# Perceiver block, first cross-attention: context rows rounded one step sooner, first moved chunk rounded between two exponentials, four zero products ahead of the first weighing

## The chip, the core and the metric

The kernel runs on one core of a Trainium2 chip. The metric is the device time of one execution in microseconds (us). The engines are TensorE (PE in the profile: matrix products; PEld: its weight loads), VectorE (DVE), ScalarE (ACT), GpSimd (POOL) and SyncE (SP), which here issues all transfers. Each engine takes its instructions in the order in which they are written and waits at semaphores; nothing else orders them.

## What is computed

Six layers run one after the other on x, 2 batches of 128 rows of 128 numbers, each added to x after a layer norm: a cross-attention, a latent attention, a mixture of 8 experts, a sparse cross-attention, a self-attention and a mixture of 16 experts. The change lies in the first alone:

```python
q = x1 @ Wq                      # x1: (2, 128, 128), 16 heads of 64
k, v = jnp.split(x2 @ Wkv, 2, axis=-1)       # x2: context, (2, 2048, 128)
attn = softmax(einsum('bhid,bhjd->bhij', q, k) * SCALE)
out = einsum('bhij,bhjd->bhid', attn, v)
x = x + out @ Wo + bo
```

## The kernel before

**Two moved matrices.** The keys' weights are multiplied into the queries (`make_q`, `make_qk`), so that a head's scores are one product of 128 queries with the 2048 raw context columns, and its weighted sum is a product of the 2048 probabilities with the raw context rows; the values' weights come after it (`project_v`). Every fp32 operand is split into a rounded part (hi, made by a copy on ACT) and the rest (lo, a subtraction on DVE or POOL), and a product is three products: hi·hi, lo·hi, hi·lo (lines 613 to 615 for scores, 635 to 637 for weighings).

**The software pipeline.** 32 (batch, head) pairs are 32 steps, each in two halves of 1024 keys. In a step, PE makes the two halves' scores (`scores(step, 0)` and `scores(step, 1)`, in a ring of three PSUM slots), DVE takes their maxima (`half_max`), ACT the exponentials (`exp_half`), DVE transposes 32x32 squares of them (`square`, written in place in y_sq), and SP moves them for a pair of heads to z_sq with 16 transfers (line 500), so that keys lie on the partitions. The moved pair comes back in four chunks m of 1024 columns: ACT rounds one (`d_round(m)`: dT_hi), POOL takes the rest (`rest`, line 386: dT_lo), and PE weighs the context rows with it (`weigh(m)`). Weighing runs LAG = 6 steps behind the scores: `weigh(0)` is the first, in step 6, between `scores(6, 0)` and `scores(6, 1)`. In the first steps PE, ACT and DVE also make the remaining queries and keys' products (`make_q`, `make_qk`, `copy_q`, `copy_qk`, `qk_rest`).

**The waits that matter.** `scores` of half q waits until the exponential of half q - 2 is done, so `scores(6, 0)` waits for `exp_half(4, 1)` and `scores(6, 1)` for `exp_half(5, 0)`. `weigh(0)` waits for the rest of chunk 0, and for the rests of the context rows (split_lo). The rows of batch 0 are split in four pieces g: `split_n(0, g)` on ACT (line 1019: ctx_hi), then on POOL (line 1279: ctx_lo). ACT's order is the loop over steps: rounding of chunks, the copies for queries and keys, the two exponentials of the step, and then in steps 1 to 4 a piece of the context rows. `d_round(0)` and `d_round(1)` come at the head of step 5. `d_round` waits until all 16 transfers of its pair have landed. POOL's order is four pieces of context rows, then `xb` (x plus a bias row) and `neg_nbias` behind a wait for the small loads (lines 1283 to 1285), then the rests of the chunks. `keep_warm(bank, count)` gives PE products of zeros (128x256) into a PSUM bank that is not in use; it stands at the kernel's start and in later layers.

Of the kernel before, what the change touches and what calls it, by code (L numbers as in the profile page):

```python
# [97 lines left out]
def build(nc, ins, out):  # L98
    with ExitStack() as ctx:
# [453 lines left out]
        def _(pe):  # L553
# [22 lines left out]
            def make_q(i):  # L576

                if i:
                    pe.wait_ge(load["wqk1"], 32)
                    pe.wait_ge(qk_lo_done, 2 * i - 1)  # L580
                else:
                    pe.wait_ge(load["wq"], 16)
                for t in range(2):
                    last = mm(q_bank(i)[:, t * T:(t + 1) * T], wq0[:, (2 * i + t) * P:(2 * i + t + 1) * P], xnT[:],
                              start=True, stop=True)
                last.then_inc(q0_psum, 1)
# [101 lines left out]
            for step in range(NHS):  # L688
                if step < H and step % 2 == 0:
                    pe.wait_ge(qk_lo_done, step // 2 + 1)  # L690
                w = step - LAG
                scores(step, 0)
                if step in (0, 1, 3, 4):
                    make_qk((1, 2, 0, 5, 6)[step])
                if step == 2:
                    make_q(2)
                if w >= 0:
                    weigh(2 * w)
                scores(step, 1)
                if step in (1, 2, 4):  # L700
                    make_qk((0, 3, 4, 0, 7)[step])
                if step in (0, 3):
                    make_q(1 if step == 0 else 3)
                if w >= 2 and w % 2 == 0:
                    project_v(w // 2 - 1)
                if w >= 0:
                    weigh(2 * w + 1)
# [309 lines left out]
        def _(act):  # L1017
# [55 lines left out]
            def exp_half(hs, p):  # L1073

                pr = hs // 2
                act.wait_ge(maxed, hs + 1)
                if hs % 2 == 0 and pr >= 2:
                    act.wait_ge(spread[pr % 2][p], 128 * (pr // 2))
                out_t, keys = y_half(hs, p), slot(2 * hs + p)
                if pr == NPR - 1:  # L1080
                    out_t = y_sq[:, pr % 2, :, :, :].rearrange("p c h n -> p (c h n)")
                    out_t = out_t[:, hs % 2 * CTX:(hs % 2 + 1) * CTX].rearrange("p (k c i) -> p c k i", k=NBLK, c=4)
                    out_t, keys = out_t[:, 2 * p:2 * p + 2], keys.rearrange("p c (k i) -> p c k i", k=NBLK)
                nc.scalar.activation(out_t, keys, ACT.Exp, bias=nmax[:, hs % 2:hs % 2 + 1], scale=SCALE0,  # L1084
                                     accum_out=rowsum[:, hs, p:p + 1]).then_inc(exped, 1)
# [13 lines left out]
            for step in range(NHS + LAG):  # L1099
                w = step - LAG  # L1100
                ahead = 2 * (w + 1)
                if w >= 2 and w % 2 == 0:
                    copy_u(w // 2 - 1)
                for m in (ahead, ahead + 1):
                    if 0 <= m < ND:
                        d_round(m)
                    elif ND <= m < NCH:
                        e_round(m)
                if step in (0, 1, 3, 4):
                    copy_qk((1, 2, 0, 5, 6)[step])  # L1110
                if step == 2:
                    copy_q(2)
                if step in (1, 2, 4):
                    copy_qk((0, 3, 4, 0, 7)[step])
                if step in (0, 3):
                    copy_q(1 if step == 0 else 3)
                if step < NHS:
                    exp_half(step, 0)
                    exp_half(step, 1)
                if 1 <= step <= CH:  # L1120
                    split_n(0, step - 1)
                if LAG <= step < LAG + CH:
                    split_T(1, step - LAG)
                if H + 1 <= step <= H + CH:
                    split_n(1, step - H - 1)
# [145 lines left out]
        @block.gpsimd  # L1271
        def _(pool):
            nc.gpsimd.memset(zeros[:], 0.0).then_inc(warm, 1)

            def split_n(b, g):

                hi_t, lo_t, src = ctx_part(b, g)
                pool.wait_ge(split_hi, CH * b + g + 1)
                nc.gpsimd.tensor_tensor(lo_t, src, hi_t, ALU.subtract).then_inc(split_lo, 1)

            for g in range(CH):
                split_n(0, g)
            pool.wait_ge(load["small"], 16 * N_SMALL)
            nc.gpsimd.tensor_tensor(xb[:], x[:], bc(bias_rows[:, 0:D], 1, B), ALU.add).then_inc(xb_done, 1)
            nc.gpsimd.tensor_scalar(neg_nbias[:], nbias[:], -1.0, None, ALU.mult).then_inc(zeroed, 1)

            for m in range(ND):
                if m in ON_DVE:
                    continue
                pool.wait_ge(d_hi, m + 1)  # L1290
                rest(nc.gpsimd, m).then_inc(d_lo, 1)
                step = m // 2 + LAG - 1
                if m % 2 and step in (LAG + 1, LAG + 3, LAG + 5, LAG + 7):
                    c = (step - LAG - 1) // 2
                    hi_t, lo_t, src = ctxT_part(1, c)
                    pool.wait_ge(splitT_hi, CH + c + 1)
                    nc.gpsimd.tensor_tensor(lo_t, src, hi_t, ALU.subtract).then_inc(splitT_pool, 1)
                if m % 2 and H + 2 <= step < H + 2 + CH:
                    split_n(1, step - H - 2)

            pool.wait_ge(turned, 4)
            pool.wait_ge(*rest_done(ND - 2))
            nc.gpsimd.memset(vx[:, :, :, DC:DC + 1], 1.0)
            nc.gpsimd.memset(vx[:, :, :, DC + 1:HR], 0.0).then_inc(zeroed, 1)
            nc.gpsimd.memset(qbd_m[:], 0.0).then_inc(zeroed, 1)
            pool.wait_ge(o_psum, NPR)
            nc.gpsimd.memset(v1[:, :, :, DA:DA + 1], 1.0).then_inc(zeroed, 1)

            pool.wait_ge(kc_read, 1)
            nc.gpsimd.tensor_tensor(kr[:], kr[:], bc(ropek[:], 1, 4), ALU.add).then_inc(kr_done, 1)  # L1310
            pool.wait_ge(kr_done, 1)

            pool.wait_ge(q_terms, 1)
            pool.wait_ge(zeroed, 4)
            for b in range(B):
                place_q(nc.gpsimd, b, 3).then_inc(qbd_m_pool, 1)
                pool.wait_ge(qbd_m_pool, b + 1)

            for i in range(2 * B):
                pool.wait_ge(ms_exp, i + 1)  # L1320
                part = pm[:, i // 2, 2 * (i % 2):2 * (i % 2) + 2, :, :].rearrange("p g j s -> p (g j) s")
                nc.gpsimd.affine_select(out=part, in_=part, compare_op=ALU.is_ge, fill=0.0, base=0,
                                        pattern=[[0, 8], [1, S]], channel_multiplier=-1).then_inc(ms_masked, 1)

            items = [item for gap in FILL for item in gap]
            for n, (kind, i) in enumerate(items):
                if kind == "k":
                    cols = slice(i * 512, (i + 1) * 512)
                    pool.wait_ge(kv_act, n + 1)
                    nc.gpsimd.tensor_tensor(k1_lo[:, cols], k1_raw[:, cols], k1_hi[:, cols],  # L1330
                                            ALU.subtract).then_inc(k1_split, 1)


            pool.wait_ge(q1s_done, 2)
            pool.wait_ge(keep_done, 1)
            for c in range(COMBOS):
                if c + 1 < COMBOS:
                    spread_q(nc.gpsimd, c + 1).then_inc(qbd_pool, 1)
                pool.wait_ge(relu_done, c + 1)
                heads = w_first[:].rearrange("p (h n) -> p h n", h=4)  # L1340
                nc.gpsimd.tensor_tensor(heads, heads, bc(keep[:, c // 4, :], 1, 4), ALU.mult).then_inc(kept, 1)  # L1341
                pool.wait_ge(kept, c + 1)
                if c:
                    pool.wait_ge(pv1_done, UNITS * c)
                nc.gpsimd.tensor_tensor(p_first[:], w_first[:], w_first[:], ALU.mult).then_inc(sq_pool, 1)

            for e in range(E1 + 1):
                pool.wait_ge(y1_scaled, e + 1)
                if e:
                    pool.wait_ge(y1_pool, e)  # L1350
                nc.gpsimd.tensor_tensor(x[:, 1, :], x[:, 1, :], y_scaled[:, e % 3, :], ALU.add).then_inc(y1_pool, 1)  # L1351
# [401 lines left out]
```

## Time and profile before

| | us |
|---|---|
| time before, median of 3 runs (450.06 to 452.09) | 450.44 |
| the profiled execution's own time | 450.48 |
| its span, first to last instruction | 448.8 |
| PE busy (share of the span) | 409.2 (91%) |
| DVE busy | 333.8 (74%) |
| ACT busy | 272.2 (61%) |
| POOL busy | 223.8 (50%) |

The table is to be read from the top: a span nearly as long as the time, and one engine that is busy for nine tenths of it. Such a total doesn't say what an edit in one stage is worth; that is read from the instructions around it.

### The profile page before, as it was taken

What the parts mean: (1) busy time and instruction counts of PE and PEld (TensorE: products, weight loads), DVE (VectorE), ACT (ScalarE), POOL (GpSimd) and SP (SyncE); (2) the same over time, 40 slices, a digit from 0 to 9 for tenths busy, and PEclk for the clock granted to TensorE, in tenths of its full rate; (3) what the DMA queues carried; (4) which work ended last, traced back from release to release, by engine and by line L of the source; (5) the groups of instructions that cost most, each with busy time, mean ns of one, the idle gap of its engine ahead of it and who ended that gap; (6) DMA issues with size and microseconds to landing.
All of it is one profiled execution on the core that took longest, in us unless ns stands there. A gap on an engine that the chain in (4) does not pass through costs nothing.

```text
span 448.8 us, 8235 instructions
## 1 busy us (share of the span) xinstructions
PE 409.2 (91%) x3214; PEld 338.2 (75%) x3214; DVE 333.8 (74%) x518; ACT 272.2 (61%) x398; POOL 223.8 (50%) x134
## 2 busy tenths in 40 slices
PE   8997799999989999998999886999799999976996
PEld 6765699999978999998987345664567888854795
DVE  4799688888888889875634847505899999953764
ACT  3477588777877777776622463210189999953244
POOL 0022889998789988774502473000056655500024
PEclk9999899999999999999999996999999999998999
DMA  6958767879998787877950000899950000010000
GB/s 204 259 157 197 180 148 161 197 177 210 212 207 194 160 182 160 198 172 200 428 216 0 1 1 0 183 210 197 229 231 1 4 1 3 3 32 0 0 2 12
DMA packets 19510, 59.81 MB, mean 133 GB/s; under 512 B 5904, under 2 KB 7696, under 8 KB 18064
## 3 DMA queue, kind: packets, MB, share of 16 engines
q1 hardware_dynamic: 19472, 59.30, 53.7%
q8 instruction: 25, 0.41, 0.4%
q14 instruction: 13, 0.11, 0.1%
HBM read 19.30 MB, written 0.13 MB: 43 GB/s over the span
## 4 chain that ended last, share of the span: by engine, by line
PE 55%; DVE 16%; SPq 8%; issue 7%; DMA 6%; ACT 5%; POOL 2%; POOLq 0%; ACTq 0%; DVEq 0%
PE ps L635 6%; SPq L533 6%; PE ps L637 6%; PE ps L636 6%; PE ps L613 5%; PE ps L614 5%; PE ps L615 5%; DMA kstack<-k_lo 4%; PE ps L990 3%; PE ps L896 3%; PE ps L917 3%; DVE w_ring L1570 3%; DVE max L1416 3%; DVE y_sq L1406 2%; PE ps L802 2%
## 5 line engine op out<-in xcount | busy, mean ns | idle before, releaser
L386 POOL TENSOR_TENSOR dT_lo<-z_sq,dT_hi 128x1024 fp32r<-128x1024 f32 x56 | 133.1, 2402 | 27.6 <-ACT dT_hi L1019 27.5
L1084 ACT ACTIVATE y_sq<-ps,nmax 128x1024 f32<-128x1024 f32 x64 | 70.8, 1113 | 40.7 <-DVE nmax L1445 38.5
L1416 DVE TENSOR_REDUCE max<-ps 128x1 f32<-128x1024 f32 x64 | 78.0, 1218 | 22.4 <-PE ps L615 22.3
L635 PE MATMUL ps<-dT_hi,ctx_hi 128*128 128x256 f32 x256 | 74.6, 291 | 5.2 <-POOL dT_lo L386 5.2
L1406 DVE STREAM_TRANSPOSE y_sq<-y_sq 128x1024 f32<-128x1024 f32 x60 | 74.1, 1234 | 0.0
L637 PE MATMUL ps<-dT_hi,ctx_lo 128*128 128x256 f32 x256 | 72.9, 285 | 0.0
L636 PE MATMUL ps<-dT_lo,ctx_hi 128*128 128x256 f32 x256 | 72.7, 284 | 0.0
L1570 DVE SCALAR_TENSOR_TENSOR w_ring<-ps,neg_nbias,cap 128x1024 f32<-128x1024 f32 x56 | 67.6, 1277 | 3.2 <-PE ps L896 3.2
L1019 ACT ACTIVATE dT_hi<-z_sq 128x1024 fp32r<-128x1024 f32 x60 | 61.5, 1059 | 4.3 <-PE ps L637 4.2
L1223 ACT ACTIVATE p_ring<-w_ring,nbias_sb 128x1024 f32<-128x1024 f32 x56 | 62.2, 1145 | 1.5 <-DVE w_ring L1570 0.8
L635 PEld LDWEIGHTS ps<-dT_hi,ctx_hi 128*128 128x128 f32 x256 | 49.2, 192 | 8.3 <-issue 5.7
L613 PE MATMUL ps<-ctxT_hi,qk_hi 128*128 128x512 f32 x128 | 52.7, 411 | 3.0 <-ACT y_sq L1084 2.7
L614 PE MATMUL ps<-ctxT_hi,qk_lo 128*128 128x512 f32 x128 | 50.7, 396 | 0.0
L636 PEld LDWEIGHTS ps<-dT_lo,ctx_hi 128*128 128x128 f32 x256 | 49.3, 193 | 1.4
L615 PE MATMUL ps<-ctxT_lo,qk_hi 128*128 128x512 f32 x128 | 50.2, 392 | 0.0
L637 PEld LDWEIGHTS ps<-dT_hi,ctx_lo 128*128 128x128 f32 x256 | 49.2, 192 | 0.0
L896 PE MATMUL ps<-qbd,kstack 128*128 128x256 f32 x256 | 39.5, 296 | 3.2 <-DMA kstack<-k_lo 2.5
L896 PEld LDWEIGHTS ps<-qbd,kstack 128*128 128x128 f32 x256 | 32.6, 190 | 10.7 <-issue 4.6
L917 PE MATMUL ps<-p_ring,v 128*9 128x128 f32 x896 | 30.9, 273 | 2.4 <-ACT p_ring L1223 2.1
L1341 POOL TENSOR_TENSOR w_first<-w_first,keep 128x1024 f32<-128x1024 f32 x8 | 19.2, 2400 | 25.4 <-ACT w_first L1203 25.4
L613 PEld LDWEIGHTS ps<-ctxT_hi,qk_hi 128*128 128x128 f32 x128 | 24.5, 192 | 8.3 <-ACT y_sq L1084 4.3
L1351 POOL TENSOR_TENSOR x<-x,y_scaled 128x128 f32<-128x128 f32 x17 | 7.7, 456 | 45.3 <-ACT y_scaled L1255 43.9
(210 smaller groups left out, 653.1 us busy)
## 6 DMA issues: line engine op xcount, KB each, us to landing
z_sq<-y_sq SPq DMA_DIRECT2D x240, 128.0 KB, 2.4
w_sb<-in_w SPq DMA_DIRECT2D x2, 2048.0 KB, 15.5
kstack<-k_hi SPq DMA_DIRECT2D x8, 512.0 KB, 10.7
kstack<-k_lo SPq DMA_DIRECT2D x8, 512.0 KB, 12.1
ctx_raw<-in_ctx_nat SPq DMA_DIRECT2D x8, 256.0 KB, 8.2
ctxT_raw<-in_ctx_t SPq DMA_DIRECT2D x1, 2048.0 KB, 8.9
wg_sb<-in_wg SPq DMA_DIRECT2D x1, 1088.0 KB, 13.9
wu_sb<-in_wu SPq DMA_DIRECT2D x1, 1088.0 KB, 17.2
```

Of the source, the lines that this page charges most:

```text
L386: return engine.tensor_tensor(d_ring(dT_lo, m), z_chunk(m), d_ring(dT_hi, m), ALU.subtract)
L613: mm(acc, qk_hi[:, h, b, :], hi_t, start=True, stop=False)
L614: mm(acc, qk_lo[:, h, b, :], hi_t, start=False, stop=False)
L615: last = mm(acc, qk_hi[:, h, b, :], lo_t, start=False, stop=True)
L635: mm(acc, hi[:, k, :], dT_hi[m % 3][:, cols], start=(k == 0), stop=False)
L636: mm(acc, hi[:, k, :], dT_lo[m % 3][:, cols], start=False, stop=False)
L637: last = mm(acc, lo[:, k, :], dT_hi[m % 3][:, cols], start=False, stop=(k == NBLK - 1))
L896: last = mm(dst, kstack[:, g, at:at + P], qbd[:, b, g, 2 * a:2 * a + 2, :], start=True, stop=True)
L1084: nc.scalar.activation(out_t, keys, ACT.Exp, bias=nmax[:, hs % 2:hs % 2 + 1], scale=SCALE0, accum_out=rowsum[:, hs, p:p + 1]).then_inc(exp ...
L1406: v.transpose(y_half(hs, p), y_half(hs, p)).then_inc(squared, 1)
L1416: return v.tensor_reduce(max2[:, 2 * (hs % 2) + p:2 * (hs % 2) + p + 1], slot(2 * hs + p), AX.XY, ALU.max)
L1570: v.scalar_tensor_tensor(w_ring[:, (at - 1) % 3, :].rearrange("p (h n) -> p h n", h=4), ps[:, bank:bank + 2, :].rearrange("p a (h n) -> p ...
```

## The change

Four edits in the first cross-attention. On ACT the four pieces of context rows are split in steps 0 to 3 and no longer in steps 1 to 4. `d_round(0)` moves from the head of step 5 to step 4, between its two exponentials; `d_round(1)` stays. On POOL, `xb` and `neg_nbias`, with their wait for the small loads, move from behind the fourth piece to behind the second. On PE, ahead of `weigh(0)` and behind `scores(6, 0)`, a wait for the last keys' rest (`qk_lo_done`, which `weigh(0)` had anyway) and four zero products into bank 7 are added.

```diff
@@ TensorE, loop over steps
                 if step == 2:
                     make_q(2)
+                if w == 0:
+                    pe.wait_ge(qk_lo_done, H // 2)
+                    keep_warm(7, 4)
                 if w >= 0:
                     weigh(2 * w)
                 scores(step, 1)
@@ ScalarE, loop over steps
                 for m in (ahead, ahead + 1):
-                    if 0 <= m < ND:
+                    if 0 < m < ND:
                         d_round(m)
@@
                 if step < NHS:
                     exp_half(step, 0)
+                    if step == LAG - 2:
+                        d_round(0)
                     exp_half(step, 1)
-                if 1 <= step <= CH:
-                    split_n(0, step - 1)
+                if step < CH:
+                    split_n(0, step)
@@ GpSimd
             for g in range(CH):
                 split_n(0, g)
-            pool.wait_ge(load["small"], 16 * N_SMALL)
-            nc.gpsimd.tensor_tensor(xb[:], x[:], bc(bias_rows[:, 0:D], 1, B), ALU.add).then_inc(xb_done, 1)
-            nc.gpsimd.tensor_scalar(neg_nbias[:], nbias[:], -1.0, None, ALU.mult).then_inc(zeroed, 1)
+                if g == 1:
+                    pool.wait_ge(load["small"], 16 * N_SMALL)
+                    nc.gpsimd.tensor_tensor(xb[:], x[:], bc(bias_rows[:, 0:D], 1, B), ALU.add).then_inc(xb_done, 1)
+                    nc.gpsimd.tensor_scalar(neg_nbias[:], nbias[:], -1.0, None, ALU.mult).then_inc(zeroed, 1)
```

## Rows read from the trace of the kernel before

**Rows 1.** Waits of PE, 50 to 220 us: engine line, releaser, us in total, times, longest.
```profile
PE ps L635 <- POOL dT_lo L386: 2.0, 2, 1.3
```

**Rows 2.** Chain that ended last, in order of time: start us, us, engine, tile, line.
```profile
14.67 0.86 PE ps L596 x4
...
43.25 1.30 POOL ctx_lo L1279
44.55 0.68 POOL xb L1284
45.41 2.32 POOL dT_lo L386
```

**Rows 3.** Timeline of PE: start us, us, line, operation, tiles, count, idle before.
```profile
41.61 0.50 PE L613 MATMUL ps<-ctxT_hi,qk_hi 128*128 128x512 f32 x1 [1.53 <-ACT y_sq L1084]
...
43.12 0.39 PE L613 MATMUL ps<-ctxT_hi,qk_hi 128*128 128x512 f32 x1
...
47.87 0.36 PE L635 MATMUL ps<-dT_hi,ctx_hi 128*128 128x256 f32 x1 [3.20 <-POOL dT_lo L386]
...
52.30 0.28 PE L635 MATMUL ps<-dT_hi,ctx_hi 128*128 128x256 f32 x1
...
53.72 0.40 PE L613 MATMUL ps<-ctxT_hi,qk_hi 128*128 128x512 f32 x1
...
55.11 0.28 PE L635 MATMUL ps<-dT_hi,ctx_hi 128*128 128x256 f32 x1
```

**Rows 4.** Stretches: length; busy PE, PEld, DVE, ACT, POOL; granted clock; DMA share, GB/s.
```profile
27.00:36.00 9.00, 8.21 (x34) 6.10 (x34) 8.93 (x12) 5.61 (x10) 2.02 (x2) 1.00 0.74 167
...
47.00:48.00 1.00, 0.13 (x1) 0.17 (x2) 1.00 (x2) 1.00 (x3) 1.00 (x2) 1.00 0.88 205
...
49.00:50.00 1.00, 1.00 (x6) 1.00 (x6) 0.09 (x1) 0.00 (x0) 1.00 (x1) 0.50 0.61 127
```

**Rows 5.** Timeline of ACT, steps 0 to 6.
```profile
20.66 0.59 ACT L1019 ACTIVATE qk_hi<-ps 128x512 fp32r<-128x512 f32 x1
...
37.10 0.63 ACT L1019 ACTIVATE ctx_hi<-ctx_raw 128x512 fp32r<-128x512 f32 x1
...
40.35 1.11 ACT L1084 ACTIVATE y_sq<-ps,nmax 128x1024 f32<-128x1024 f32 x1 [1.03 <-DVE nmax L1445]
...
42.54 0.62 ACT L1019 ACTIVATE ctx_hi<-ctx_raw 128x512 fp32r<-128x512 f32 x1
43.06 2.00 ACT L1019 ACTIVATE dT_hi<-z_sq 128x1024 fp32r<-128x1024 f32 x2
45.72 1.11 ACT L1084 ACTIVATE y_sq<-ps,nmax 128x1024 f32<-128x1024 f32 x1 [0.65 <-DVE nmax L1445]
```

**Rows 6.** Timeline of DVE: a keys' rest in step 1, square(5, 0) in step 6.
```profile
21.51 0.65 DVE L1395 TENSOR_TENSOR qk_lo<-ps,qk_hi 128x512 fp32r<-128x512 f32 x1
...
47.87 1.23 DVE L1406 STREAM_TRANSPOSE y_sq<-y_sq 128x1024 f32<-128x1024 f32 x1
```

**Rows 7.** Tile ctx_raw, 0 to 45 us: durations ns, first and last start; landing.
```profile
L459 SPq DMA_DIRECT2D ctx_raw<-in_ctx_nat x4: 667/707/1135, 5.5 to 8.2; - x4
...
DMA to landing us min/median/max: 10.3/10.7/11.9
```

**Rows 8.** Line 500, 27 to 38 us: the 16 transfers of pair 0.
```profile
L500 SPq DMA_DIRECT2D z_sq<-y_sq x16: 586/594/655, 27.6 to 37.2; - x16
...
DMA to landing us min/median/max: 2.3/2.5/2.9
```

**Rows 9.** Timeline of SP: issue of the last small load.
```profile
16.98 0.44 SPq L459 DMA_DIRECT2D nbias_sb<-in_nbias  x1
```

**Rows 10.** DMA issues, 0 to 75 us: KB each, median us from issue to landing.
```profile
nbias_sb<-in_nbias SPq DMA_DIRECT2D x1, 0.5 KB, 7.0
```

**Rows 11.** Stretches as in rows 4, of later layers.
```profile
399.00:403.00 4.00, 1.95 (x14) 1.43 (x15) 1.34 (x6) 0.66 (x2) 0.00 (x0) 1.00 0.01 4
403.00:406.00 3.00, 3.00 (x10) 2.38 (x10) 2.48 (x14) 0.00 (x0) 0.00 (x0) 0.53 0.00 0
```

## The prediction

> **What bounds the kernel now.** Two things have to be read: which engine sets the pace of the long loop, and what breaks its pace. First the waits of TensorE in the steady part of the loop. In the 170 us from 50 to 220 us its largest wait is for the rests of moved chunks, 2.0 us in two pieces [rows 1]. TensorE is the bound there, and whatever comes ahead of that part moves the end one for one, as long as the others keep up.
>
> Second, the chain that ended last, around the one place where TensorE breaks off: the first weighing. The links are serial work of GpSimd: the last piece of context rows, 1.30 us from 43.25, then xb, then the rest of chunk 0, 2.32 us from 45.41 [rows 2]. TensorE's own timeline shows the price: `weigh(0)` starts at 47.87 after 3.20 us of idle time, and `weigh(1)` starts at 52.30 [rows 3]. In between lie one weighing and one half's scores, which at full pace take 1.42 us (52.30 to 53.72) and 1.39 us (53.72 to 55.11), 2.81 together [rows 3]. Here they took 52.30 - 47.87 = 4.43 us.
>
> The stretches of time say why: the granted clock is 1.00 until 48 us and 0.50 from 49 to 50 [rows 4], so 2.4 GHz and then 1.2 GHz, after TensorE had been nearly idle. The clock's fall costs 4.43 - 2.81 = 1.6 us. The break thus costs 3.2 + 1.6 = 4.8 us. Ahead of it VectorE sets the pace: busy for 8.93 of the 9 us from 27 to 36 [rows 4].
>
> **ScalarE, step 0.** A piece of context rows now stands behind the exponentials of step 0, ahead of the copy of keys' products at 20.66. Such a piece holds ScalarE 0.52 us (42.54 to 43.06) [rows 5]. So that copy (0.59 us) runs from 21.18 to 21.77, and VectorE's rest of it, which started at 21.51 without a gap, starts at about 21.8 [rows 6]: 0.3 us later. As VectorE has no slack from there to step 6, everything behind it comes 0.3 us later. Bounds: nothing, if a gap somewhere swallows it, and 0.5 us, the whole piece. I take 0.3, which follows link by link. In steps 1 to 3 a piece stands where one stood. Those four pieces' subtractions on GpSimd run when it would have been idle (their waits for ScalarE were the only thing ahead of them).
>
> The piece needs its rows landed. The four transfers were issued from 5.5 to 8.2 us and take 10.3 to 11.9 [rows 7], so they are there by 8.2 + 11.9 = 20.1 at the latest, 0.6 us ahead of 20.66. No wait.
>
> **ScalarE, steps 4 and 5.** The first exponential of step 4 started at 40.35, two of them held ScalarE to 42.54, then a piece of rows to 43.06, then two roundings of chunks, 2.00 us [rows 5]. Now: first exponential 40.65 (with the 0.3), `d_round(0)` at 40.65 + 1.10 = 41.75, second exponential at 42.75, `d_round(1)` at 43.85 to 44.9. The exponentials of step 5 wait for the maximum as before: 45.72 + 0.3 = 46.02, and ScalarE is free by then. `d_round(0)` waits for the 16 transfers of pair 0. The last was issued at 37.2 and they take at most 2.9 us [rows 8]: 40.1, with the delay 40.4, against 41.75.
>
> **GpSimd.** xb and its wait now stand behind the second piece, at about 28. The last of the small loads is issued at 16.98 [rows 9] and takes 7.0 us [rows 10], so it landed by 24; no wait, and nobody waits for xb here. The fourth piece is rounded in step 3 where the third stood, 37.10 [rows 5] + 0.3, reaches GpSimd at about 38 and is done by 39.5. What was 2.16 us of serial work (43.25 to 45.41) [rows 2] is gone from the front of chunk 0. The rest of chunk 0 starts when its rounding ends, 41.75 + 1.05 + 0.1 = 42.9, ends at 42.9 + 2.32 = 45.2, and TensorE could weigh at 45.4 (the step from 47.73 to 47.87). It had been 47.87.
>
> **What is late next.** Now TensorE itself. `scores(6, 0)` waits for the second exponential of step 4, which `d_round(0)` pushed back by 1.0. From start of an exponential to the scores that it releases lie 1.26 us (40.35 [rows 5] to 41.61 [rows 3]), so `scores(6, 0)` starts at 42.75 + 1.26 = 44.01 where it started at 43.12, and takes 1.51 us after a gap (41.61 to 43.12) [rows 3]: 45.52. The rest of chunk 0 is ready just ahead of that, so the wait of `weigh(0)` is gone to nothing.
>
> The zero products stand in this same path. Four 128x256 products in fp32 took 0.86 us [rows 2], so `weigh(0)` starts at 46.38 and ends at 47.80. Their added wait, for the last keys' rest, ended about 43.5 and is hidden by the scores. Next, `scores(6, 1)` needs the first exponential of step 5: 46.02 + 1.26 = 47.28, so it would have waited to 47.28 had the zeros not been there. Without them: weigh(0) from 45.52 to 46.94, scores from 47.28 with 1.51 to 48.79. With them: 47.80 + 1.39 = 49.19. The zeros cost 0.4 us by this sum and nothing more, and buy a TensorE that is busy without a break from 44.0.
>
> **The sum.** `weigh(1)` starts at 49.19 where it started at 52.30: a gain of 3.1 us. Chunk 1 is ready at 47.7 (GpSimd from 45.2, 2.4 us), in time. Chunk 2 is rounded behind step 5's exponentials, from 46.02 + 2.19 = 48.21 to 49.26; its rest is ready at about 51.85, and `weigh(2)` comes at 49.19 + 2.81 = 52.00. Tight, but in time; a miss costs some 0.1. From there the old order holds with every start 3.1 us sooner, since all later transfers are released by the work and not by a date. 450.48 - 3.1 = 447.4. The profiled execution lies 0.04 from the median of the runs, 450.44, so the same number stands for both. Bounds: delay of step 0 nothing (3.4 gained, 447.1); zeros that cost nothing as well (3.8, 446.7); delay 0.5 and a late chunk 2 (2.7, 447.8).
>
> **Rival 1: the clock falls all the same.** In the new order TensorE is idle from 40.4 to 41.9 and again from 43.4 to 44.0, so of 3.6 us it works 1.5. In a later layer, from 399 to 403, it works 1.95 us of 4, in small pieces, and the clock is 0.53 in the stretch behind it [rows 11]. So such a thin stretch can be enough. Against it: the first of these idle times, 1.53 us ahead of 41.61 [rows 3], was there before and the clock stayed at 1.00, and the new gap behind it is only 0.6. Its price is that of before, 1.6 us, all on the path: 449.0. The Trainium skill (TensorE: Matmul & The Clock Gate, section "What's actually happening") holds that the throttled state is the default, released by activity, and that the watching runs freely beside the kernel, so that its moment differs from run to run. By it some executions would show 449.0 and others 447.4; this trace, with one execution, can't tell.
>
> **Rival 2: VectorE takes over.** `square(5, 0)` started at 47.87 [rows 6], so now at 48.2, and holds VectorE for 1.15 us, to 49.3. The maximum of `scores(6, 1)`, which ends at about 49.3, follows without a gap; then 1.25 us to the bias, the exponential at 50.9, and `scores(7, 1)` released at 52.2, against TensorE's arrival at 52.00 + 1.42 = 53.4. The margin is 1.2 us. If the early steps cost VectorE and ScalarE together 2 us more than I worked out, weighing would be held by 0.8 to 1.5 us: about 448.6.
>
> **Rival 3: slower.** The first piece of context rows stalls ScalarE in step 0. Every microsecond for which the rows land after 20.66 is a microsecond for the copy behind it, VectorE and the whole front. The gain is used up when they land 3.1 us late, at 23.8, and the kernel is slower by 0.5% from 26.0 (2.25 us more). Priced at 6 us late: 447.4 + 6 = 453.4. For it: much else is queued behind the same issue. Against it: 20.1 at the latest by the rows [rows 7], and the changed order issues nothing ahead of these transfers.
>
> **Rival 4: the change doesn't do what it says.** If the wait moved elsewhere wholly (say, chunk 1 or 2 late by as much), the time would be 450.4. The roundings' times above leave no room for more than a few tenths.
>
> **How the numbers follow.** Forecast, clock holds: 0.70, 446.7 to 447.9. Rival 1: 0.16, at 449.0. Rival 2: 0.06, at 448.6. Rival 3: 0.03. Rival 4: 0.05. The range reaches from 446.6 to 449.1. About 0.5% is what a measurement of this kernel can tell from no change, that is 448.2 here. Faster by more than that: the forecast and a little of rival 2, 0.72. Within it: 0.25. Slower: 0.03.
>
> **What would show it.** Right: `weigh(0)` near 46.4 with four zero products and no gap ahead of it, `weigh(1)` near 49.2, the granted clock 1.00 from 44 to 52, `scores(6, 0)` near 44.0 behind the second exponential of step 4, and the whole of step 1 behind 21.5 later by 0.3. Wrong: a clock of 0.5 near 46 to 50 (rival 1), a gap on ScalarE ahead of the first piece of context rows in step 0 (rival 3), idle time ahead of `weigh(1)` or `weigh(2)` with GpSimd as releaser, or a wait of ScalarE for pair 0's transfers at 41.75.

## The result, and the profile after

The changed kernel takes 448.39 us (median of 14 runs, 447.0 to 450.45) against 450.63 us before (14 runs, 447.97 to 452.09). The ratio is 0.9956, with an interval of 0.9938 to 0.9974: faster by 0.44%, or 2.0 us by the ratio. Forecast were 447.4 us, 3.1 us less than before, and a chance of 0.72 that it would be faster by over 0.5%. The direction held; two thirds of the size came. A gain of 0.44% is less than the 0.5% of the forecast, so what came is the case that had a chance of 0.25. 448.39 us lies inside the stated range (446.6 to 449.1), but above the bounds of the sum itself (446.7 to 447.9): it is inside only because the range was widened for rivals.

The profiled execution took 447.62 us. Its page begins:

```profile
span 445.9 us, 8251 instructions
...
PE 408.6 (92%) x3222; PEld 338.5 (76%) x3222; DVE 333.9 (75%) x518; ACT 272.1 (61%) x398; POOL 223.9 (50%) x134
```

TensorE has 3222 product instructions in it, eight more than the 3214 of before, for an edit that adds four products. The reason stands below.

The span is 2.9 us shorter, but not all of that is the change. The first exponential starts at 17.96 us here and at 18.47 in before's execution, where nothing ahead of it had been edited; another execution of the kernel before has it at 17.96 too. So executions are compared below by **G, the time from the start of the first exponential to the start of `weigh(2)`**, from where on TensorE sets the pace up to a wait near 130 us. Before, G is 55.11 [rows 3] - 18.47 = 36.64 us.

ScalarE's timeline after, from the first exponential to the second of step 4:

```profile
17.96 1.11 ACT L1087 ACTIVATE y_sq<-ps,nmax 128x1024 f32<-128x1024 f32 x1
...
20.15 0.63 ACT L1022 ACTIVATE ctx_hi<-ctx_raw 128x512 fp32r<-128x512 f32 x1
20.67 0.59 ACT L1022 ACTIVATE qk_hi<-ps 128x512 fp32r<-128x512 f32 x1
...
40.17 1.11 ACT L1087 ACTIVATE y_sq<-ps,nmax 128x1024 f32<-128x1024 f32 x1 [1.03 <-DVE nmax L1451]
...
41.27 1.05 ACT L1022 ACTIVATE dT_hi<-z_sq 128x1024 fp32r<-128x1024 f32 x1
42.22 1.10 ACT L1087 ACTIVATE y_sq<-ps,nmax 128x1024 f32<-128x1024 f32 x1
```

The first piece of context rows runs at 20.15 with no wait ahead of it, and the copy behind it starts 0.52 later. The first chunk's rounding lies between the exponentials of step 4, again with no wait. VectorE's rest and GpSimd's pieces, in their timelines:

```profile
21.30 0.69 DVE L1401 TENSOR_TENSOR qk_lo<-ps,qk_hi 128x512 fp32r<-128x512 f32 x1 [0.23 <-ACT qk_hi L1022]
```

```profile
27.54 0.74 POOL L1290 TENSOR_TENSOR xb<-x,bias_rows 128x256 f32<-128x256 f32 x1
...
37.62 1.28 POOL L1284 TENSOR_TENSOR ctx_lo<-ctx_raw,ctx_hi 128x512 fp32r<-128x512 f32 x1 [4.68 <-ACT ctx_hi L1022]
42.40 4.72 POOL L386 TENSOR_TENSOR dT_lo<-z_sq,dT_hi 128x1024 fp32r<-128x1024 f32 x2 [3.49 <-ACT dT_hi L1022]
```

Counted from the first exponential, the rest starts at 3.34 us, against 3.04 before [rows 6]: the 0.3 us of delay. GpSimd now waits 3.49 us for chunk 0 instead of holding it up [rows 2]. TensorE's timeline, and below it the stretches of time around the first weighing:

```profile
43.56 0.47 PE L613 MATMUL ps<-ctxT_hi,qk_hi 128*128 128x512 f32 x1 [0.46 <-ACT y_sq L1087]
...
45.01 1.89 PE L568 MATMUL ps<-zeros 128*128 128x256 f32 x8
46.54 0.47 PE L635 MATMUL ps<-dT_hi,ctx_hi 128*128 128x256 f32 x1
...
49.55 0.28 PE L635 MATMUL ps<-dT_hi,ctx_hi 128*128 128x256 f32 x1
...
52.37 0.28 PE L635 MATMUL ps<-dT_hi,ctx_hi 128*128 128x256 f32 x1
```

```profile
44.00:45.00 1.00, 1.00 (x6) 0.81 (x5) 1.00 (x2) 0.36 (x1) 1.00 (x2) 1.00 0.86 197
...
47.00:48.00 1.00, 1.00 (x11) 1.00 (x10) 1.00 (x2) 1.00 (x3) 0.12 (x1) 1.00 1.02 234
48.00:49.00 1.00, 1.00 (x7) 0.87 (x6) 0.91 (x1) 1.00 (x2) 0.14 (x1) 1.00 0.91 209
49.00:50.00 1.00, 1.00 (x8) 0.87 (x7) 0.25 (x1) 0.73 (x1) 1.00 (x1) 1.00 0.35 74
```

The 3.20 us of idle time are gone (0.46 us stand ahead of `scores(6, 0)` instead), and the clock is 1.00 where it had been 0.50 [rows 4]. G is 52.37 - 17.96 = 34.41 us, 2.23 less than before. The zero products are listed x8 and hold TensorE until `weigh(0)`. In the steady part nothing has changed, as the waits of TensorE from 50 to 220 us show beside [rows 1]:

```profile
PE ps L635 <- POOL dT_lo L386: 1.9, 2, 1.2
```

### The profile page after: what moved, and what is told of

It is laid out like the page before. It is cut to its first block, busy times and chain, and to the rows that moved or that the text cites. A ratio compares the mean times of both kernels' runs of the same rounds, so it can differ in the third digit from the quotient of the medians.

```text
span 445.9 us, 8251 instructions
## 1 busy us (share of the span) xinstructions
PE 408.6 (92%) x3222; PEld 338.5 (76%) x3222; DVE 333.9 (75%) x518; ACT 272.1 (61%) x398; POOL 223.9 (50%) x134
## 4 chain that ended last, share of the span: by engine, by line
PE 56%; DVE 14%; SPq 8%; issue 7%; DMA 6%; ACT 6%; POOL 1%; POOLq 0%; ACTq 0%; DVEq 0%
SPq L533 6%; PE ps L635 6%; PE ps L637 6%; PE ps L636 6%; PE ps L613 5%; PE ps L614 5%; PE ps L615 5%; DMA kstack<-k_lo 4%; PE ps L993 3%; PE ps L899 3%; PE ps L920 3%; DVE w_ring L1576 3%; DVE max L1422 3%; DVE y_sq L1412 2%; PE ps L568 2%
## 5 line engine op out<-in xcount | busy, mean ns | idle before, releaser
L899 PE MATMUL ps<-qbd,kstack 128*128 128x256 f32 x256 | 40.6, 304 | 2.0 <-DMA kstack<-k_lo 1.8
L899 PEld LDWEIGHTS ps<-qbd,kstack 128*128 128x128 f32 x256 | 34.0, 198 | 9.2 <-issue 4.3
L421 POOL TENSOR_TENSOR qbd<-q1s,headsel_sb 128x512 fp32r<-128x512 f32 x7 | 7.3, 1040 | 46.5 <-DVE q1s L1560 46.5
```

Of the source, the lines that this page charges most:

```text
L899: last = mm(dst, kstack[:, g, at:at + P], qbd[:, b, g, 2 * a:2 * a + 2, :], start=True, stop=True)
```

## The experiments

The table gives each kernel's G from its profile, with the G that was expected, then the time from the first exponential to the weighing near 130 us that ends TensorE's longest later wait, the granted clock around the first weighings (44 to 52 us), and the timed ratio to the kernel before. Each row is one profiled execution. The timings alone, with intervals of some 0.3% to either side (1.3 us), could not part most neighbours.

| kernel | G expected, us | G, us | to the weighing near 130 us, us | clock | median us (runs) | ratio, interval |
|---|---|---|---|---|---|---|
| before | | 36.64 | 114.12 | 0.5 for a while | 450.63 (14) | 1 |
| before, once more | 36.6 | 37.89 | 115.11 | 0.5 for longer | 453.58 (1) | |
| changed | | 34.41 | 111.76 | 1.00 | 448.39 (14) | 0.9956, 0.9938 to 0.9974 |
| changed, no zeros | 33.4 | 33.45 | 110.97 | 1.00 | 447.57 (12) | 0.9942, 0.9913 to 0.9971 |
| changed, no zeros, once more | 33.4 | 33.46 | 110.77 | 1.00 | 446.23 (1) | |
| changed, two zeros | 33.5 | 33.58 | 111.05 | 1.00 | 447.94 (9) | 0.9932, 0.9903 to 0.9961 |
| changed, eight zeros | 36.2 | 36.17 | 113.89 | 1.00 | 450.81 (10) | 0.9986, 0.9952 to 1.002 |
| before + zeros | 35.0 | 35.12 | 112.24 | 1.00 | 448.73 (12) | 0.9956, 0.9934 to 0.9977 |
| before + rows sooner | 33.6 | 33.75 | 111.64 | 1.00 | 447.26 (10) | 0.9906, 0.9874 to 0.9937 |
| before + chunk 0 between exponentials | 37.6 | 37.33 | 115.27 | 0.5 for a while | 452.54 (10) | 1.0046, 1.0007 to 1.0085 |
| before + xb sooner | 35.8 or 34.2 | 35.79 | 113.02 | 0.5 for a while | 448.89 (10) | 0.995, 0.9917 to 0.9983 |
| changed, no zeros, first piece in a gap | 33.1 | 33.12 | 110.92 | 1.00 | 446.6 (6) | 0.9917, 0.9888 to 0.9946 |
| the same again | 33.1 | 33.12 | 111.02 | 1.00 | 447.81 (9) | 0.9916, 0.9885 to 0.9947 |
| before + rows sooner, first piece in a gap | 33.4 | 33.43 | 110.93 | 1.00 | 447.56 (11) | 0.9926, 0.9898 to 0.9954 |

**How far a step of G counts.** The steps of G stay as they are until TensorE's wait near 130 us, for the rest of a chunk. There ScalarE had waited for a transfer of moved squares, and so the rest was late. Two kernels of the table that differ by 0.33 in G, without zeros and the same with the first piece in a gap, in ScalarE's and TensorE's timelines (without zeros first):

```profile
123.99 1.12 ACT L1086 ACTIVATE y_sq<-ps,nmax 128x1024 f32<-128x1024 f32 x1 [2.17 <-DMA z_sq<-y_sq]
...
129.26 0.36 PE L635 MATMUL ps<-dT_hi,ctx_hi 128*128 128x256 f32 x1 [1.28 <-POOL dT_lo L386]
```

```profile
123.76 1.12 ACT L1086 ACTIVATE y_sq<-ps,nmax 128x1024 f32<-128x1024 f32 x1 [2.48 <-DMA z_sq<-y_sq]
...
129.00 0.35 PE L635 MATMUL ps<-dT_hi,ctx_hi 128*128 128x256 f32 x1 [1.57 <-POOL dT_lo L386]
```

The exponential starts 105.70 us after the first one in the first kernel (123.99 - 18.29) and 105.68 in the second (123.76 - 18.08), so the 0.3 us is gone in a longer wait. Steps of 0.8 us and more are still seen behind it, with up to 0.5 us more or less than in G; steps of 0.3 us are not, as two executions of one kernel differ by 0.1 to 0.2 there. Why those transfers come when they do was not followed.

### The zero products

```diff
                 if w == 0:
                     pe.wait_ge(qk_lo_done, H // 2)
-                    keep_warm(7, 4)
```

> The changed kernel without the four zero products; the wait for the last keys' rest stays. I measure G, the time from the start of the first exponential to the start of weigh(2): 55.11 - 18.47 = 36.64 us before, 52.37 - 17.96 = 34.41 changed. Theory: the zero products are eight instructions of 0.22 us, 1.75 us on TensorE's path, and were costed at half. Without them weigh(0) starts when scores(6, 0) end, about 27.3 us after the first exponential instead of 28.6; scores(6, 1) then wait for the first exponential of step 5 and weigh(2) for the rest of chunk 2, so G is about 33.4, 1.0 less than changed, and the time about 447.4 against 448.4, with a granted clock of 1.00 from 44 to 50 us. Rival (the zeros hold the clock up): the clock falls to 0.5 behind the thin stretch, G is 35.0 and the time 449.0.

TensorE's timeline without zeros:

```profile
43.90 0.47 PE L613 MATMUL ps<-ctxT_hi,qk_hi 128*128 128x512 f32 x1 [0.47 <-ACT y_sq L1086]
...
45.36 0.28 PE L635 MATMUL ps<-dT_hi,ctx_hi 128*128 128x256 f32 x1
...
47.13 0.50 PE L613 MATMUL ps<-ctxT_hi,qk_hi 128*128 128x512 f32 x1 [0.18 <-ACT y_sq L1086]
...
48.62 0.28 PE L635 MATMUL ps<-dT_hi,ctx_hi 128*128 128x256 f32 x1
...
51.74 0.36 PE L635 MATMUL ps<-dT_hi,ctx_hi 128*128 128x256 f32 x1
```

Its stretches of time:

```profile
46.00:47.00 1.00, 0.95 (x8) 0.74 (x7) 1.00 (x2) 1.00 (x3) 1.00 (x1) 1.00 1.04 234
...
48.00:49.00 1.00, 1.00 (x8) 0.87 (x7) 1.00 (x2) 1.00 (x3) 0.00 (x0) 1.00 0.93 209
```

Its first exponential starts at 18.29, so G is 33.45, 0.96 less than changed. `weigh(0)` follows the scores with no gap, the scores behind it wait 0.18 us for an exponential, and the clock stays at 1.00 in every stretch from 40 to 53 us. In the two executions profiled, the zeros hold up nothing that would have fallen. By the timing, 447.57 against 448.39, the two can't be told apart, as their intervals overlap.

The same with two and with eight zero products: `keep_warm(7, 2)` and `keep_warm(7, 8)`.

> The changed kernel with two zero products (four instructions) in place of four, which is what the prediction had costed. Theory: TensorE's path is shorter by 0.87 us, G is 33.5 and the time 447.5; all idle time ahead of weigh(0) is still nothing. Rival (the zeros must fill the whole stretch for the clock): a clock of 0.5 somewhere from 44 to 50 us, G 34.5 to 35.

> The changed kernel with eight zero products (sixteen instructions) in place of four. Theory: every zero product lies on TensorE's path, 0.44 us each, so G is 34.41 + 1.75 = 36.2 and the time 1.7 us above the changed kernel's, about 450.2. Rival (the path is GpSimd's or ScalarE's and hides them): G stays near 34.4.

Eight zero products appear as sixteen instructions in TensorE's timeline:

```profile
45.28 3.61 PE L568 MATMUL ps<-zeros 128*128 128x256 f32 x16
...
54.37 0.28 PE L635 MATMUL ps<-dT_hi,ctx_hi 128*128 128x256 f32 x1
```

G is 54.37 - 18.20 = 36.17, 1.76 above changed for four more products, so a zero product costs 0.44 us here. From four to two the gain is 0.83 (34.41 to 33.58), and from two to none only 0.13: there the path has passed to the exponentials and to the rest of chunk 2.

### The zero products where TensorE is idle

The kernel before, with the three added lines of the change on TensorE and nothing else.

> The kernel before with the zero products alone, behind scores(6, 0). There they lie in 3.2 us of idle time, 1.75 us of them, and cost nothing on the path. Theory: the clock is held at 1.00, the idle time ahead of weigh(0) falls from 3.2 to 1.5 us with weigh(0) at the same place, and weigh(0) with scores(6, 1) take 2.81 instead of 4.43 us: G 35.0, time 449.0. Rival (idle time alone doesn't set the clock, or its fall comes elsewhere): G stays 36.6, time 450.6.

TensorE's timeline, and the stretches while the clock had been at 0.5 before [rows 4]:

```profile
44.14 1.89 PE L568 MATMUL ps<-zeros 128*128 128x256 f32 x8
...
47.52 0.36 PE L635 MATMUL ps<-dT_hi,ctx_hi 128*128 128x256 f32 x1 [1.49 <-POOL dT_lo L386]
```

```profile
48.00:49.00 1.00, 1.00 (x10) 1.00 (x10) 0.73 (x1) 0.61 (x1) 1.00 (x1) 1.00 0.95 213
49.00:50.00 1.00, 1.00 (x7) 0.82 (x6) 0.00 (x0) 0.69 (x1) 1.00 (x2) 1.00 0.38 82
```

`weigh(0)` starts 29.41 us after the first exponential, as before (47.87 - 18.47 = 29.40), after 1.49 us of idle time instead of 3.20. The weighing and the scores behind it take 2.89 us instead of 4.43. So in this place the same four products cost nothing and give back 1.5 us of clock. The rest of the change made them needless: it leaves no such idle time.

### The three moves, one at a time

```diff
-                if 1 <= step <= CH:
-                    split_n(0, step - 1)
+                if step < CH:
+                    split_n(0, step)
```

> The kernel before with one edit: the four pieces of context rows split in steps 0 to 3. G is the time from the first exponential to weigh(2), 36.64 us before and 34.41 changed. Theory: the last piece no longer stands ahead of the first two roundings, and the last subtraction and xb are off the path of chunk 0. Rounding of chunk 0 at 42.5 + 0.3, its rest from 44.0 to 46.3, weigh(0) at 46.4 instead of 47.9 on the scale of before. The idle time is 1.5 us, the clock holds, G 33.6 and the time 447.7. Rival (each of the edits is needed): the clock falls all the same, G 35.2 and the time 449.2.

TensorE's timeline of that kernel, and below it two of its stretches:

```profile
46.20 0.36 PE L635 MATMUL ps<-dT_hi,ctx_hi 128*128 128x256 f32 x1 [1.55 <-POOL dT_lo L386]
...
51.90 0.28 PE L635 MATMUL ps<-dT_hi,ctx_hi 128*128 128x256 f32 x1
```

```profile
46.00:47.00 1.00, 0.81 (x7) 0.84 (x8) 1.00 (x2) 1.00 (x3) 1.00 (x2) 1.00 0.93 205
47.00:48.00 1.00, 1.00 (x10) 0.96 (x9) 1.00 (x2) 1.00 (x3) 1.00 (x1) 1.00 0.87 201
```

The idle time is 1.55 us, and the clock stays at 1.00. This edit alone has a smaller G (51.90 - 18.15 = 33.75) than the whole change (34.41), and a ratio of 0.9906. Of that lead little is left behind the wait near 130 us (111.64 against 111.76): the edit alone is worth about as much as all four. xb, which it leaves behind the fourth piece, has become harmless, as that piece is done at 39.1 us:

```profile
37.82 1.28 POOL L1279 TENSOR_TENSOR ctx_lo<-ctx_raw,ctx_hi 128x512 fp32r<-128x512 f32 x1 [4.69 <-ACT ctx_hi L1019]
39.06 0.74 POOL L1284 TENSOR_TENSOR xb<-x,bias_rows 128x256 f32<-128x256 f32 x1
...
43.70 4.71 POOL L386 TENSOR_TENSOR dT_lo<-z_sq,dT_hi 128x1024 fp32r<-128x1024 f32 x2 [3.71 <-ACT dT_hi L1019]
```

Above is GpSimd's timeline of that kernel. Next, `d_round(0)` between the exponentials of step 4, alone:

> The kernel before with one edit: the first chunk rounded between the two exponentials of step 4. Theory: the chunk isn't what is late, GpSimd is. The last piece of context rows is rounded 1.0 us later, so its subtraction, xb and the rest of chunk 0 come 1.0 us later: weigh(0) at 48.9 on the scale of before, 1.0 later, the clock falls as before, G 37.6 and the time 451.5, slower than before. Rival (the earlier rounding helps by itself): G below 36.6.

GpSimd's timeline shows what happens to the order:

```profile
43.92 1.29 POOL L1281 TENSOR_TENSOR ctx_lo<-ctx_raw,ctx_hi 128x512 fp32r<-128x512 f32 x1 [5.11 <-ACT ctx_hi L1019]
45.18 0.72 POOL L1286 TENSOR_TENSOR xb<-x,bias_rows 128x256 f32<-128x256 f32 x1
...
46.05 4.66 POOL L386 TENSOR_TENSOR dT_lo<-z_sq,dT_hi 128x1024 fp32r<-128x1024 f32 x2
```

The chunk is rounded sooner, the last piece of rows later, and the chunk's rest waits behind that piece: on the scale of the first exponential (18.20 in this execution) it starts 0.93 later than before. G is 0.69 higher and the kernel slower, by 0.46% with an interval clear of one. The edit hurts alone. It was expected to cost 1.0; `weigh(0)` does come 0.94 later, but weighing and scores took 4.17 us instead of 4.43 at the reduced clock.

Last, xb and neg_nbias behind the second piece, alone:

> The kernel before with one edit: xb and neg_nbias behind the second piece on GpSimd. Theory: 0.86 us (44.55 to 45.41) leave the chain, weigh(0) comes 0.9 sooner, after 2.3 us of idle time. If the clock falls as before, G is 35.8 and the time 449.7; if 2.3 us of idle time don't let it fall, G is 34.2 and the time 448.1. Rival (xb is hidden behind the rounding): G 36.6.

The stretches of that kernel show which of the two it was:

```profile
46.00:48.00 2.00, 1.24 (x10) 1.27 (x11) 2.00 (x3) 2.00 (x5) 2.00 (x2) 1.00 0.89 205
48.00:50.00 2.00, 2.00 (x8) 1.71 (x7) 0.84 (x1) 1.77 (x2) 2.00 (x2) 0.51 0.61 133
```

The idle time was 2.38 us and the clock fell all the same. G is 0.85 less, the time of the two small instructions and no more.

### The clock of other executions

> The kernel before once more, for its clock. Theory (the clock falls behind the idle stretch of 3.2 us in every execution): 0.5 somewhere from 44 to 53 us, weigh(0) with scores(6, 1) 4.4 us, G 36.6. Rival (the moment differs from run to run and some executions escape): clock 1.00 all through, 2.8 us, G 35.0.

The clock falls, as the theory had it, but for longer than it had it. The stretches of this second execution:

```profile
46.00:48.00 2.00, 0.63 (x3) 0.66 (x4) 2.00 (x3) 2.00 (x5) 2.00 (x2) 0.67 0.94 215
48.00:50.00 2.00, 2.00 (x11) 2.00 (x11) 0.58 (x1) 0.45 (x1) 2.00 (x2) 0.50 0.61 135
50.00:52.00 2.00, 2.00 (x7) 1.61 (x6) 0.00 (x0) 1.06 (x1) 2.00 (x2) 0.50 0.89 203
52.00:54.00 2.00, 2.00 (x11) 1.81 (x11) 1.13 (x1) 0.00 (x0) 2.00 (x1) 0.62 0.96 215
```

It is down from ahead of 48 to behind 52 us. G is 37.89, 1.25 more than in the first execution of the same kernel, and this execution took 453.58 us. Measured against it, the changed kernel's G would be 3.48 us less and not 2.23, so a gain against the kernel before has the length of the clock's fall in it; timed, it is 1.2 to 2.8 us by the interval.

> The changed kernel without zero products once more, for its clock. Theory: 1.00 from 40 to 52 us, G 33.4. Rival (the zeros are an insurance that some executions need): 0.5 somewhere there, G 35.

It was 1.00 throughout, G 33.46, time 446.23.

### A version that is better

The change without zeros, and with the first piece of rows moved out of the way of VectorE:

```diff
                 if step in (0, 1, 3, 4):
                     copy_qk((1, 2, 0, 5, 6)[step])
+                if step == 1:
+                    split_n(0, 0)
...
-                if step < CH:
+                if 1 <= step < CH:
                     split_n(0, step)
```

> The changed kernel without zeros, and with the first piece of context rows on ScalarE not behind step 0's exponentials but between the two copies at the head of step 1, where ScalarE waits for TensorE for over 0.5 us. Theory: VectorE's rest in step 1 starts without the 0.3 us delay, everything to weigh(2) comes 0.3 us sooner than without zeros: G 33.1, time 447.1. Rival (the 0.3 us is swallowed elsewhere): G as without zeros, 33.4.

ScalarE's timeline: the piece now fills time in which ScalarE waits for TensorE anyway, 0.54 us of which are left over. VectorE's below it: its rest starts 21.11 - 18.08 = 3.03 us after the first exponential, as before.

```profile
20.27 0.60 ACT L1021 ACTIVATE qk_hi<-ps 128x512 fp32r<-128x512 f32 x1
20.75 0.64 ACT L1021 ACTIVATE ctx_hi<-ctx_raw 128x512 fp32r<-128x512 f32 x1
21.93 0.60 ACT L1021 ACTIVATE qk_hi<-ps 128x512 fp32r<-128x512 f32 x1 [0.54 <-PE ps L596]
```

```profile
21.11 0.65 DVE L1402 TENSOR_TENSOR qk_lo<-ps,qk_hi 128x512 fp32r<-128x512 f32 x1
```

G is 33.12. It was timed again beside the kernel before with only the rows moved in this way:

> The best kernel so far once more, timed beside rows_in_gap: the changed kernel without zeros and with its first piece between the copies of step 1. Theory: G 33.1 again, clock 1.00 from 40 to 52 us, time 0 to 0.5 us below rows_in_gap and some 1.3 us below the changed kernel, near 447.0.

> The kernel before with the four pieces of context rows sooner, the first of them between the two copies at the head of step 1; rounding of chunk 0, xb and TensorE's order as before. Theory: b_rows without its 0.3 us delay: weigh(0) at 46.1 on the scale of before after 1.5 us of idle time, clock 1.00, G 33.4, time about 447.0. Against piece-in-gap without zeros (G 33.12) this tells what the moved rounding is worth: 0.3 us. Rival (the idle time of 1.5 us lets the clock fall): G 35.0, time 448.7.

G came as expected in both, 33.12 and 33.43, so the moved rounding with the moved xb is worth 0.3 us of G once the zeros are gone. Behind the wait near 130 us nothing of that is left (110.92 and 111.02 against 110.93), and the 0.33 us by which G fell when the piece was put into the gap is not left either (110.97 and 110.77 without zeros). The times, 447.81 and 447.56, don't tell the two apart; the ratios, 0.9916 and 0.9926, lie below the changed kernel's 0.9956 by more than the difference of G would give, with intervals that overlap. So the one edit of `rows_in_gap`, rows sooner with the first piece in a gap, does what the four of the change do, and 1.0 us of G or 0.8 us behind the later wait (110.93 against 111.76) more. Without zeros, placing the piece in the gap gained nothing that these runs show in the time.

## Why the prediction was right, and where it was wrong

**What was late, and the chain.** Right. GpSimd's serial work stood ahead of chunk 0. Each link costs what its row says: 0.85 us for xb and neg_nbias.

**The early delay.** Right: 0.3 us at VectorE's rest in step 1, and 0.33 of G came back when the piece was put into a gap (33.45 to 33.12), though not behind the wait near 130 us. No wait for the rows' landing, none for pair 0's transfers, none for the small loads.

**What is late next.** Right in the order of events. From the first exponential, `d_round(0)` starts at 41.27 - 17.96 = 23.31 us; forecast on the scale of before were 41.75 - 18.47 = 23.28. `scores(6, 0)` start at 25.60 against 44.01 - 18.47 = 25.54.

**The zero products: wrong, and this term accounts for the error.** The step reads "Four 128x256 products in fp32 took 0.86 us". The row behind it [rows 2] says x4, but those are four instructions of two products: `make_qk` makes two. Here a product of plain fp32 operands is recorded as two instructions, one of the rounded parts (fp32r, in scores and weighings) as one. The kernel's own warm-up says the same, seven products and 14 instructions. Four zero products are thus eight instructions and cost 1.76 us, not 0.86: the eight-zero kernel shows 0.44 us each. With 0.9 more on TensorE's path, `weigh(1)` comes 31.59 us after the first exponential instead of the forecast 30.72, and the gain is 2.2 instead of 3.1 us. The step's second sentence fell with it: the zeros don't cost "0.4 us by this sum and nothing more". On `weigh(1)` they cost 1.26 (31.59 against 30.33 without them), of which 0.96 is left at `weigh(2)`. The rest of the sum holds: the prediction's own figure without zeros, 48.79, is 30.32 us after the first exponential, and 30.33 was measured.

**"Released by the work and not by a date".** This holds for the change (from 2.23 us at `weigh(2)` to 2.36 behind the wait near 130 us), but not for small steps: there ScalarE waits for transfers, and 0.3 us got lost in it.

**Rival 1, the clock falls all the same.** Not seen in any profile of a kernel with the rows moved sooner, with zeros or without (nine profiles): the idle time is at most 1.55 us there. The Trainium skill (TensorE: Matmul & The Clock Gate, section "What's actually happening") states that the watch on TensorE's activity runs freely and isn't reset when a kernel starts, and that the moment of the transition therefore varies. This case agrees for the kernel before: two executions with 3.20 and 3.26 us of idle time lost about 1.6 and 2.9 us to it (G against the 35.0 at full clock). In the first the clock was still 1.00 when `weigh(0)` started, in the second it was down ahead of it (0.67 from 46 to 48 us). For the changed kernel that the clock never falls is shown by single profiles only; its other executions carry no trace of this stretch, and 447.0 to 450.45 us leave room for it. Their mean granted clock over the whole execution points the same way, without showing this stretch: 0.983 on average over its 14 runs, against 0.978 over the 26 runs of the kernel before that were timed beside the first experiments.

**Rivals 2 to 4.** VectorE had 0.84 us to spare ahead of the maximum of `scores(6, 1)` in the changed kernel, and didn't take over. The rows landed in time. The wait did not move elsewhere: from 50 to 220 us TensorE waits 1.9 us for rests of chunks, against 2.0 before.

**Chances.** 0.72 for more than 0.5% rested on a gain of 3.1 us, with 0.8 us between it (447.4) and that bound (448.2). The mis-sized term alone ate that margin. It was stated as certain, with only a cheaper bound beside it and no dearer one.

## What to carry to other kernels

Count instructions, not calls, before a row is used as a price: take a row whose number of products in the code is known, and divide. Filler work for the clock is free only where the engine has idle time in the same change; when another edit removes that time, the filler turns into path, so each filler is to be priced again after every edit ahead of it. Where several edits are aimed at one wait, try each alone: here one of three moves alone gave as much as the whole change, and one alone made the kernel slower. A gain at the start of a long stage is to be looked for again at its end: here 0.3 us of it was gone behind a later wait.

## What was not expected of the hardware

The fall of TensorE's clock behind the same idle time lasted longer in one execution than in another and cost 1.25 us more of G. Together with the clock's falls in later layers (0.76 from 246 to 250 us in the execution with two zeros, 1.00 in the changed kernel's) it may be what spreads the kernel before from 447.97 to 452.09 us. Time and clock do go together: in 19 timed runs of that kernel the fastest, 448.23 us, has a mean granted clock of 0.989 and the slowest, 453.87 us, one of 0.970. Which of the falls makes which part of the spread was not measured. Products of zeros held the clock up too: with 1.75 us of them in the idle stretch it stayed at 1.00 in the one execution profiled, and the timed ratio, 0.9956, agrees with a gain of about that size.
